# The products of e with v moved between the two kinds of scores in the two attentions

## The diff under test

In each half step the products of `e` with `v` are issued between `pe_sq` and `pe_st`, where they had been issued behind both. Nothing else differs; the other engines keep their programs.

```diff
@@ -1389,10 +1389,10 @@
                     for i in range(KT):
                         if t < STEPS:
                             pe_sq(pe, t, i)
+                        if 0 <= st - 1 < STEPS:
+                            pe_pv(pe, st - 1, i)
                         if 0 <= st < STEPS:
                             pe_st(pe, st, i)
-                        if 0 <= st - 1 < STEPS:
-                            pe_pv(pe, st - 1, i)
 
                         if j == 0 and i == 0 and 0 <= w - 3:
                             pe_out(pe, w - 3)
```

## The program it belongs to

```python
q = (x @ Wq + bq) * hd ** -0.5          # 16 heads of 8 channels
k = x @ Wk
v = x @ Wv + bv
scores = einsum('bqhd,bkhd->bhqk', q, k)
scores = where(allowed, scores, finfo.min)
attn = softmax(scores, axis=-1)
out = einsum('bhqk,bkhd->bqhd', attn, v).reshape(B, T, D)
return out @ Wo + bo
```

## Baseline

| what | before |
|---|---|
| time, median of 3 (lowest to highest) | 1197.46 us (1189.33 to 1203.91) |
| profiled execution: own time, span | 1201.1 us, 1199.8 us |
| busy over the span: PE, PEld | 908.1 us (76%), 560.7 us (47%) |
| busy over the span: DVE, ACT, POOL | 775.8 us (65%), 519.2 us (43%), 531.2 us (44%) |
| PE busy, 550 to 580 us (first attention) | 25.05 of 30 us |
| PE busy, 940 to 970 us (second attention) | 26.49 of 30 us |
| DVE and ACT busy, 550 to 580 us | 22.48 us, 16.67 us |
| granted TensorE clock, both stretches | 1.00 |

### Profiler output for the unedited kernel

The page is one execution under the profiler, slowest core; times in us unless marked ns, Lnnn a source line. Parts: engine busy times, 40 slices in busy tenths (PEclk is TensorE's granted clock), DMA queues, the critical chain, the costliest instruction groups (busy, mean ns, idle before and its releaser), DMA issues. The chain is left out here.

```text
span 1199.8 us, 17874 instructions
## 1 busy us (share of the span) xinstructions
PE 908.1 (76%) x6006; PEld 560.7 (47%) x6006; DVE 775.8 (65%) x1640; ACT 519.2 (43%) x1014; POOL 531.2 (44%) x419
## 2 busy tenths in 40 slices
PE   3788888687982975888887939944689897884993
PEld 1233343233651453455444639822456564463981
DVE  6699999996248356677747763454566664776335
ACT  1787767431322310555566732221244444772220
POOL 3498979893043138445002136756131200212672
PEclk9898999898996986899998989975799999897997
DMA  6531414105500006233303011213523410001122
GB/s 228 186 117 70 143 44 143 44 1 135 146 2 1 1 1 181 73 106 91 85 2 141 1 42 43 49 42 96 130 68 95 107 42 2 1 2 44 41 47 78
DMA packets 69952, 86.02 MB, mean 72 GB/s; under 512 B 5696, under 2 KB 57896, under 8 KB 67176
## 3 DMA queue, kind: packets, MB, share of 16 engines
q1 hardware_dynamic: 66920, 78.84, 22.5%
q0 software_dynamic: 2944, 6.04, 2.0%
HBM read 65.30 MB, written 19.14 MB: 70 GB/s over the span
## 5 line engine op out<-in xcount | busy, mean ns | idle before, releaser
L1439 DVE TENSOR_REDUCE at_max<-psum 128x4 f32<-128x1024 f32 (+1 forms) x128 | 147.0, 1162 | 104.4 <-PE psum L1252 104.3
L1544 ACT ACTIVATE at_e<-psum 128x1024 f32<-128x1024 f32 (+1 forms) x128 | 122.7, 959 | 111.1 <-PE psum L1279 110.3
L456 POOL TENSOR_TENSOR h_state<-h_state,c_rows 128x1024 f32<-128x1024 f32 x64 | 151.4, 2385 | 19.9 <-DVE h_state L539 18.9
L288 POOL TENSOR_TENSOR ln_rstd<-ln_var_eps,minus_half 128x4 f32<-128x4 f32 x37 | 39.0, 1056 | 242.1 <-DVE ln_var_eps L281 242.1
L539 DVE TENSOR_TENSOR_SCAN h_state<-psum,h_state 128x1024 f32<-128x1024 f32 x64 | 144.4, 2282 | 2.3 <-ACT psum L734 0.9
L598 PE MATMUL psum<-h_state,ident 128*128 128x512 f32 x256 | 123.9, 614 | 1.6 <-POOL h_state L456 1.5
L734 ACT ACTIVATE psum<-delta,pack_early 128x510 f32<-128x510 f32 x128 | 82.4, 679 | 56.1 <-DVE h_state L539 55.9
L1279 PE MATMUL psum<-at_q_stack,at_k_stack 128*128 128x256 bf16 (+1 forms) x512 | 81.3, 271 | 9.1 <-DVE at_max L1439 7.4
L1252 PE MATMUL psum<-at_k_stack,at_q_stack 96*128 96x256 bf16 (+1 forms) x512 | 84.1, 283 | 4.7 <-DMA at_k_stack<-at_k_parts 4.7
L2192 ACT ACTIVATE ex_h_t<-psum 128x512 f32<-128x512 f32 x46 | 27.5, 597 | 127.5 <-PE psum L2109 127.5
L1293 PE MATMUL psum<-at_e,at_v 128*32 128x256 f32 (+1 forms) x1024 | 78.4, 380 | 0.4 <-ACT at_v L1559 0.3
(11 more groups left out here) (314 smaller groups left out, 2040.2 us busy)
## 6 DMA issues: line engine op xcount, KB each, us to landing
c_rows<-bc_rows_scratch SPq DMA_DIRECT2D x32, 512.0 KB, 3.7
at_k_parts<-at_qk_parts SPq DMA_DIRECT2D x48, 192.0 KB, 7.0
at_q_stack<-at_q_parts SPq DMA_DIRECT2D x48, 192.0 KB
at_k_stack<-at_k_parts SPq DMA_DIRECT2D x16, 576.0 KB
toeplitz<-kernel_scratch SPq DMA_DIRECT2D x8, 1024.0 KB, 11.1
b_rows<-bc_rows_scratch SPq DMA_DIRECT2D x20, 256.0 KB, 5.1
e_w<-in_m_w_dram SPq DMA_DIRECT2D x2, 2048.0 KB, 10.1
at_q_parts<-at_qk_parts SPq DMA_DIRECT2D x16, 192.0 KB, 3.9
```

What stands on the lines that cost most here:

```text
L456: nc.gpsimd.tensor_tensor(h, h, cs[:, n:n + 1, :].to_broadcast([P, CH, BANK]), ALU.mult)\
L1439: nc.vector.tensor_reduce(mx[:, i, GS * j:GS * j + GS], slot_heads(("sq", s, i))[:, :, 0:key_end[i]], AX.X, ALU.max).then_inc(k["mx"], 1)
L1544: nc.scalar.activation(e[:, s % 2, i, :, lo:], slot_heads(unit)[:, :, lo:], ACT.Exp, scale=SCALE).then_inc(k["ex"], 1)
```

## Forecast, written ahead of the run

The prediction took PE to bound both attentions, its waits adding to the time. It summed -5 (maxima) + 8 and + 4 (copies of v) + 2 (drains) to +9 us, giving 1206 us, range 1194 to 1216 us.

## Timing with the edit

New time over old: 1.0079, so slower.

| what | before | after |
|---|---|---|
| median of 9 runs each (lowest to highest) | 1197.19 us (1189.0 to 1203.91) | 1203.22 us (1200.71 to 1209.94) |
| ratio after/before, 95% interval | | 1.0079 (1.0052 to 1.0106) |
| profiled execution: own time, span | 1201.1 us, 1199.8 us | 1209.94 us, 1208.6 us |
| granted TensorE clock, profiled execution | 0.898 | 0.893 |
| PE stands for the copy of v, first attention | 0.3 us, 1 time | 8.3 us, 8 times |

The change made the kernel slower by 0.8%, about 9.4 us of 1197 (6.2 to 12.7 us by the interval; the medians stand 6.0 us apart). The mean before, over the 64 runs of all comparisons but the first, was 0.899 as well, so the granted clock does not explain the 9.4 us.

What follows compares the result with a forecast made beforehand.

Steps and rivals of the forecast that it cites:

- -5 for shorter waits for DVE's maxima: Scores with keys on the partitions: 12.6 us in 10 waits for DVE's maximum shrink by about 5 us.
- +8 for the first attention's copy of v: Batch's first product waits for the copy: about 1.05 us for seven batches, 0.5 us for one, 8 us.
- +4 for the second attention's: Batch's first product waits for the copy of v, 0.5 us for eight batches, 4 us; projection takes PE longer.
- +2 for the drains: At the two drains, where exponentials bound, the later scores cost about 1 us each.
- waits of the products for e: Products in the new place: nothing new, since scores with queries on the partitions already wait for the same exponential.
- The rival named in the forecast: Copies of v in time, each of ten waits for maxima shrinks fully: 1190 us; no chance of its own given.

Runs made afterwards that it cites:

- relatives with 80: The change, but each batch's first and last two product groups back behind the later scores, against the kernel before: ratio 1.0035 (1.0011 to 1.0058).
- 48 groups moved: New order in the first attention only, without each batch's first and last product groups, against the kernel before: ratio 1.0021 (0.9993 to 1.0048).
- two groups back: The change, but each batch's first and last product groups back behind the later scores, against the kernel before: ratio 1.0071 (1.0043 to 1.0099).

## Review

### Why the prediction was right in its time, and wrong in two of its terms

The change puts the products of a half step (a product group) between the two kinds of scores, the later of which feed ACT's exponential.
The forecast was 1206 us, +9 us, from four terms: -5 for shorter waits for DVE's maxima, +8 for the first attention's copy of v, +4 for the second attention's, +2 for the drains. Measured were a ratio of 1.0079, about +9.4 us, and a median of 1203.22 us.

**Main cause: PE waits for ACT's copy of v in the first attention.** This term was right in mechanism and size: 8 us forecast, 8.3 us in eight waits in the trace after, where there had been 0.3 us: 0.52 us in the first batch, which has no result to copy, 1.05 us in each of the next six, and 1.49 us in the drain. It has two halves. PE comes to a batch's first product 0.5 us earlier, since the later scores no longer stand in front of it; moving that group alone made 3.0 us of waits. And the copy is later, since the product group ahead of the later scores in the half step before delays the exponential behind which ACT makes the copy; with the first group put back and all others moved, 4.8 us of waits were left. The new order in the first attention alone took 1.0087 of the time before; with the two groups about the copy (the last of a batch and the first of the next) taken out of it, it took 1.0021, 7.9 us less, with an uncertainty of about 5 us, both at a granted clock of 0.896. Moving only these two groups in both attentions took 1.0046, about 5.5 us.

The cleanest evidence is the length of one batch in the first attention at the full clock, from one transposition of its maxima to the next (rows L1260):

| what goes ahead of the later scores | one batch |
|---|---|
| nothing (before) | 19.89, 19.89 us |
| all groups (the change) | 20.80 us |
| all but the first group of a batch | 20.50, 20.41 us |
| only the first group of a batch | 20.23, 20.19 us |
| only the first and the last group of a batch | 20.87 us |
| all but the first and the last group of a batch | 19.90, 19.81 us |

The whole growth, 0.9 us in each batch, comes with the two groups and goes with them. So no cost in every half step shows there.

**The forecast 4 us in the second attention did not come (0.5 us of waits, once, in the drain).** The step that failed: I took the 0.5 us by which the product comes earlier for a wait, without laying the copy beside the scores that still stand in front. The second attention's projection ends when the scores begin; ACT copies from 0.10 to 0.55 us behind that, and those scores take PE 0.62 us. The copy was in time with 0.07 us to spare. In the first attention it was the exponential, not the projection, that held ACT. In agreement with this, the new order in the first attention alone had the full loss, 1.0087.

**The forecast gain of 5 us did not come.** The step that failed: I took PE's idle time in front of a matmul for time that PE could win by having other work. At the end of a batch DVE's chain sets the pace: a maximum, the splitting of the maxima, two more maxima and an addition, 6.84 us before and 6.95 us after, and PE may go on only behind the addition. The product moved forward filled one wait, and PE stood longer at the next. The waits in front of the later scores for the maxima and in front of the transposition for the addition (the profile calls the latter "issue") went from 7.4 + 2.3 to 5.3 + 3.8 us in the first attention and from 5.2 + 2.6 to 6.1 + 3.7 us in the second: 17.5 us before, 18.9 us after. A third wait for DVE, in front of the other transposition, for the result divided by its sums, fell from 15.1 to 13.9 us in both attentions. Together that is 32.6 us before and 32.8 us after, +0.2 us where -5 was forecast. The batches agree: those with all but the first and the last group moved forward keep PE's longer stand for the addition (0.89 us) and take 19.8 to 19.9 us, as before. In the second attention a little is lost: six batches of the second attention took 119.60 us in its old order (with only the first attention changed) and 120.12 us in the new one with the first group back, whose waits there are the same 6.1 + 3.7 us, both with one stretch at the lower clock; that is 0.5 us more.

**Drains** (the last steps of an attention, where no new scores for the maxima are made). 2 us forecast. From the last transposition of maxima to the last output product it is 15.85 us before and 17.62 us after in the first attention, 16.70 and 17.27 us in the second: 2.3 us together. Of this 1.2 and 0.5 us are the growth of the last wait for the copy of v, counted above already, so about 0.6 us is left of the 2 us; it stands beside waits of the products for e of 0.5 and 0.3 us, which the forecast had put at nothing.

So the total came out right by luck: a gain of 5 us that was not there was balanced by 3.5 us too much for the second attention's copy and 1.4 us too much for the drains. The terms as read from the traces, 0.2 + 8.0 + 0.5 + 0.6 us, make 9.3 us, if each us of waiting is taken for a us of time. The rival named in the forecast (copies in time, waits for maxima shrunk, 1190 us) was wrong in the first attention's copies and in the waits for the maxima.

**What stays open.** The kernel with 96 of the 128 groups moved, but not the two about the copy, took 1.0071 of the time before with only 0.8 us of waits for v. So taking these two groups out of the full change (1.0079) brought back about 1 us in six runs, where the waits let one expect 8. Part of that is clock: over all 144 runs, compared kernel by kernel, a clock lower by 0.01 goes with about 7 us more, and this kernel ran at 0.8943 beside 0.8988, which makes some 3 of its 8.5 us. Its relatives with 80 and 48 groups moved took 1.0035 and 1.0021, both at 0.896 beside 0.899. A cost in each half step is not what the trace shows: at the full clock the batches of the first attention were as long as before, and outside the copy, the drains and the stretches at the lower clock there is no more growth than the 0.5 us above in the second attention. In the profiled execution of this kernel the two attentions, from the first transposition of maxima to the last transposition of a result, took 157.4 and 175.5 us beside 154.1 and 170.0 us, at granted clocks of 0.94 and 0.91 beside 0.96 and 0.94, with 1.4 us of the growth in the drains. One short stretch at the lower clock makes a batch 1.6 us longer (22.44 beside 20.80 us with the full change). Whether the new order brings such stretches was not settled: putting back the half step with PE's longest stand for DVE did not bring the clock back, and the full change itself ran at 0.899.

### What to carry to other kernels

Before moving work forward in an engine's order, list what the moved work itself waits for and what now starts later on the other engines, and look one step further: here the copy that the moved product needs stood on ACT behind an exponential which the move had delayed, and the two halves added up. Idle time in front of an instruction is to be won only if the engine that ends it does not also end the next wait; follow that engine's chain to the next meeting point and compare its length, not the waits. And a sum that comes out right may rest on misses that cancel; the terms have to be measured one by one.

### What the runs showed of the hardware

- TensorE's clock fell from 2.4 to 1.2 GHz right behind one of PE's split stands for DVE, in the trace after. The windows below hold us, then busy time (and count) of PE, PEld, DVE, ACT and POOL, then PEclk. From 520 to 523 us PE is busy for 1.51 of 3 us at the full clock; in the 4 us behind it the granted clock is 0.57, so most of them at the lower level, and then full again.

```profile
520.00:523.00 3.00, 1.51 (x14) 0.90 (x18) 2.05 (x4) 1.40 (x2) 2.86 (x4) 1.00 0.00 0
523.00:527.00 4.00, 4.00 (x24) 2.33 (x20) 1.18 (x2) 1.62 (x2) 0.69 (x2) 0.57 0.27 77
527.00:533.00 6.00, 4.94 (x52) 2.94 (x50) 3.97 (x7) 2.88 (x5) 1.27 (x1) 1.00 0.85 207
```

  Stretches like it came at other batches in other kernels, in the first attention at 560 us with two groups back and nowhere past 510 us with the first group back, although the stands were alike (3.8 us of waits for the addition in both). The Trainium skill, "TensorE: Matmul & The Clock Gate", section "What's actually happening", says that the clock gate follows how busy PE has recently been and has two states of 1.2 and 2.4 GHz. By that rule, the trace agrees in the two levels and in the fall behind a stretch with little work; which stand brings it on was not to be foreseen here.

- DVE's splits of the maxima, 128x16 elements, took 0.17 to 0.18 us at 566.4 to 567.1 us of the trace before, and 1.14 and 1.19 us from 557.71 to 560.08 us, while POOL works on 128x512 elements; the split that begins at 561.44 after ends at 562.63, and POOL's operation from 561.33 to 562.60. The Trainium skill, "SBUF — State Buffer", section "SBUF: two separate sides", says that a VectorE operation with two SBUF inputs and a GpSimd operation that reads SBUF share a pair of ports, which one of them holds for a whole instruction. The trace agrees: the split ends 0.03 us behind POOL. This stretch is part of the chain that swallowed the forecast gain.
